# One buffer for the split keys and one for the split values, written in place by pieces, and a probability ring of three

## What was changed

Keys and values have one pair of buffers each. A piece (a chunk of 500 keys, or three value tiles) is overwritten once its last reader is done, and readers wait for pieces. The keys of batch b+2 are cast in units 19, 20, 21 and their low parts made in units 20, 21, 22. The values of batch b+1 are cast in units 18 and 21 and, in the step after, in units 0 and 3. The first keys of batch 1 are split behind the last scores of batch 0, ahead of its last exponential. The loads of keys and values move accordingly, the ring of split probabilities has three places.

```diff
-NP = 4
+NP = 3
-KH, VH = SK // 2, NT * D // 2
+V_TILES = 3
+V_PIECES, VP = NT // V_TILES, V_TILES * D
...
-        kT_hi = [sb(f"kT_hi{i}", [D, SK], F32R) for i in range(2)]
+        kT_hi = sb("kT_hi", [D, SK], F32R)
...
-        v_hi = [sb(f"v_hi{i}", [KT, NT * D], F32R) for i in range(2)]
+        v_hi = sb("v_hi", [KT, NT * D], F32R)
...
-            load_keys(2)
-            load_values(1)
...
-                    if k == 4 and b + 3 < B:
-                        load_keys(b + 3)
-                    if k == 6 and b + 2 < B:
-                        load_values(b + 2)
+                    if k == 0 and b + 2 < B:
+                        load_keys(b + 2)
+                    if k == 3:
+                        load_values(b + 1)
...
-                if d == 0:
-                    pe.wait_ge(s_kT_lo, 2 * (b + 1))
+                if i == 0:
+                    pe.wait_ge(s_kT_lo, NCH * b + c + 1)
...
-                if u == 0:
-                    pe.wait_ge(s_v_lo, 2 * (b + 1))
+                if u < NT and j % V_TILES == 0:
+                    pe.wait_ge(s_v_lo, V_PIECES * b + j // V_TILES + 1)
...
             def split_keys(b, c):
                 if c == 0:
                     act.wait_ge(s_raw_kT, 16 * (b + 1))
-                ks = slice(c * KH, (c + 1) * KH)
-                nc.scalar.copy(kT_hi[b % 2][:, ks], raw_kT[:, ks]).then_inc(s_kT_hi, 1)
+                if b:
+                    act.wait_ge(s_scores, CHUNKS * b - NCH + c + 1)
+                ks = slice(c * CH, (c + 1) * CH)
+                nc.scalar.copy(kT_hi[:, ks], raw_kT[:, ks]).then_inc(s_kT_hi, 1)
...
             def split_values(b, c):
...
+                if b:
+                    act.wait_ge(s_pv, UNITS * b - NT + V_TILES * (c + 1))
+                vs = slice(c * VP, (c + 1) * VP)
+                nc.scalar.copy(v_hi[:, vs], raw_v[:, vs]).then_inc(s_v_hi, 1)
...
+                    if b and u in (0, 3):
+                        split_values(b, 2 + u // 3)
...
-                    if u in (5, 6) and b < B - 2:
-                        split_keys(b + 2, u - 5)
-                    if u in (11, 12):
-                        split_values(b + 1, u - 11)
+                    if u in (19, 20, 21) and b < B - 2:
+                        split_keys(b + 2, u - 19)
+                    if u in (18, 21):
+                        split_values(b + 1, (u - 18) // 3)
...
+                if i == TILES - 1:
+                    for c in range(NCH):
+                        split_keys(1, c)
                 exponentials(0, i)
-                if i == 4:
-                    for c in range(2):
-                        split_keys(1, c)
...
+            for c in range(NCH):
+                split_first_keys(1, c)
             invert(0, TILES - 1)
-            for c in range(2):
-                split_first_keys(1, c)
...
-                    if u == CHUNKS and b < B - 2:
+                    if u == CHUNKS - NCH and b < B - 2:
                         mask_bias(n + TILES)
-                    if u >= 6 and u % NCH == 0:
-                        normalise(n + u // NCH - 2)
+                    if 6 <= u < CHUNKS and u % NCH == 0:
+                        normalise(n + u // NCH - 2)
+                    if b and u in (1, 4, 7):
+                        split_values(b, (u + 2) // 3)
+                    if u == 19:
+                        split_values(b + 1, 0)
+                    if u in (20, 21, 22) and b < B - 2:
+                        split_keys(b + 2, u - 20)
+                    if u == 23:
+                        normalise(n + TILES - 2)
                 normalise(n + TILES - 1)
```

More of the change, by code:

```diff
@@ L115, in xattn_ffn_kernel @@
         q_lo = [sb(f"q_lo{i}", [D, TILES, TR], F32R) for i in range(2)]
-        kT_hi = [sb(f"kT_hi{i}", [D, SK], F32R) for i in range(2)]
-        kT_lo = [sb(f"kT_lo{i}", [D, SK], F32R) for i in range(2)]
+        kT_hi = sb("kT_hi", [D, SK], F32R)
+        kT_lo = sb("kT_lo", [D, SK], F32R)
         raw_v = sb("raw_v", [KT, NT * D])
@@ L124, in xattn_ffn_kernel @@
         p_rows = {s: sb(f"p_rows{s}", [TR, SK]) for s in (2, 3, 4, 5, 6, 0, 1)}
-        v_hi = [sb(f"v_hi{i}", [KT, NT * D], F32R) for i in range(2)]
-        v_lo = [sb(f"v_lo{i}", [KT, NT * D], F32R) for i in range(2)]
+        v_hi = sb("v_hi", [KT, NT * D], F32R)
+        v_lo = sb("v_lo", [KT, NT * D], F32R)
         b_w = sb("b_w", [D, H, D])
@@ L285, in load_keys @@
                 if b:
-                    sp.wait_ge(s_kT_lo, 2 * b)
+                    sp.wait_ge(s_kT_lo, NCH * b)
                 sp.dma_start(raw_kT[:], t["ctxT"][b]).then_inc(s_raw_kT, 16)
@@ L290, in load_values @@
                 if b:
-                    sp.wait_ge(s_v_lo, 2 * b)
+                    sp.wait_ge(s_v_lo, V_PIECES * b)
                 sp.dma_start(raw_v[:], t["ctx"][b]).then_inc(s_raw_v, 16)
@@ L385, in score @@
                 o = scores[n % 2][0:TR, 0:CH]
-                nc.tensor.matmul(o, q_hi[q][:, i, :], kT_hi[q][:, ks], start=True, stop=False)
-                nc.tensor.matmul(o, q_lo[q][:, i, :], kT_hi[q][:, ks], start=False, stop=False)
-                nc.tensor.matmul(o, q_hi[q][:, i, :], kT_lo[q][:, ks], start=False, stop=True).then_inc(s_scores, 1)
+                nc.tensor.matmul(o, q_hi[q][:, i, :], kT_hi[:, ks], start=True, stop=False)
+                nc.tensor.matmul(o, q_lo[q][:, i, :], kT_hi[:, ks], start=False, stop=False)
+                nc.tensor.matmul(o, q_hi[q][:, i, :], kT_lo[:, ks], start=False, stop=True).then_inc(s_scores, 1)
             def turn(b, u):
@@ L405, in weigh @@
                 b, u = n // UNITS, n % UNITS
-                half, j, q, w = u // NT, u % NT, b % 2, n % NP
+                half, j, w = u // NT, u % NT, n % NP
                 vs, cols = slice(j * D, (j + 1) * D), TILES_OF[half] * TR
                 o = outT[half][:, 0:cols]
-                if u == 0:
-                    pe.wait_ge(s_v_lo, 2 * (b + 1))
+                if u < NT and j % V_TILES == 0:
+                    pe.wait_ge(s_v_lo, V_PIECES * b + j // V_TILES + 1)
                 if j == 0 and b:
@@ L413, in weigh @@
                 pe.wait_ge(s_p_lo, n + 1)
-                nc.tensor.matmul(o, v_hi[q][:, vs], p_hi[w][:, 0:cols], start=(j == 0), stop=False)
-                nc.tensor.matmul(o, v_hi[q][:, vs], p_lo[w][:, 0:cols], start=False, stop=False)
-                nc.tensor.matmul(o, v_lo[q][:, vs], p_hi[w][:, 0:cols], start=False, stop=(j == NT - 1)).then_inc(s_pv, 1)
+                nc.tensor.matmul(o, v_hi[:, vs], p_hi[w][:, 0:cols], start=(j == 0), stop=False)
+                nc.tensor.matmul(o, v_hi[:, vs], p_lo[w][:, 0:cols], start=False, stop=False)
+                nc.tensor.matmul(o, v_lo[:, vs], p_hi[w][:, 0:cols], start=False, stop=(j == NT - 1)).then_inc(s_pv, 1)
             def project(pair, k):
@@ L690, in split_values @@
                     act.wait_ge(s_raw_v, 16 * (b + 1))
-                vs = slice(c * VH, (c + 1) * VH)
-                nc.scalar.copy(v_hi[b % 2][:, vs], raw_v[:, vs]).then_inc(s_v_hi, 1)
+                if b:
+                    act.wait_ge(s_pv, UNITS * b - NT + V_TILES * (c + 1))
+                vs = slice(c * VP, (c + 1) * VP)
+                nc.scalar.copy(v_hi[:, vs], raw_v[:, vs]).then_inc(s_v_hi, 1)
             def take_queries(pair, k):
@@ L766, in _ @@
                 if i == 0:
-                    for c in range(2):
+                    for c in range(V_PIECES):
                         split_values(0, c)
+                if i == TILES - 1:
+                    for c in range(NCH):
+                        split_keys(1, c)
                 exponentials(0, i)
-                if i == 4:
-                    for c in range(2):
-                        split_keys(1, c)
             for b in range(B):
@@ L938, in split_first_keys @@
             def split_first_keys(b, c):
-                dve.wait_ge(s_kT_hi, 2 * b + c + 1)
-                ks = slice(c * KH, (c + 1) * KH)
-                nc.vector.tensor_tensor(kT_lo[b][:, ks], raw_kT[:, ks], kT_hi[b][:, ks], ALU.subtract) \
+                dve.wait_ge(s_kT_hi, NCH * b + c + 1)
+                ks = slice(c * CH, (c + 1) * CH)
+                nc.vector.tensor_tensor(kT_lo[:, ks], raw_kT[:, ks], kT_hi[:, ks], ALU.subtract) \
                     .then_inc(s_kT_lo, 1)
-            for c in range(2):
+            for c in range(NCH):
                 split_first_keys(0, c)
@@ L1269, in split_values @@
             def split_values(b, c):
-                pool.wait_ge(s_v_hi, 2 * b + c + 1)
-                vs = slice(c * VH, (c + 1) * VH)
-                nc.gpsimd.tensor_tensor(v_lo[b % 2][:, vs], raw_v[:, vs], v_hi[b % 2][:, vs], ALU.subtract) \
+                pool.wait_ge(s_v_hi, V_PIECES * b + c + 1)
+                vs = slice(c * VP, (c + 1) * VP)
+                nc.gpsimd.tensor_tensor(v_lo[:, vs], raw_v[:, vs], v_hi[:, vs], ALU.subtract) \
                     .then_inc(s_v_lo, 1)
             def split_keys(b, c):
```

(14 more changed lines are left out.)

## The program it belongs to

```
q, k, v = einsum(query, Wq), einsum(ctx, Wk), einsum(ctx, Wv)   # per head, D = 128 -> 64
logits  = q @ k.T / sqrt(56) + mask
out     = softmax(logits) @ v
x       = x + concat_heads(out) @ Wo
```

## The kernel as it stood

| | |
|---|---|
| median of 3 runs | 938.66 us (935.67 to 944.22) |
| profiled execution | 935.38 us, its span 933.5 us |
| TensorE (PE) busy | 883.4 us, 95% of the span |
| VectorE (DVE) busy | 671.8 us, 72% |
| ScalarE (ACT) busy | 559.0 us, 60% |
| GpSimd (POOL) busy | 556.7 us, 60% |
| chain that ended last | PE 87%, DVE 8%, POOL 2% |

### Profiler output for the unedited kernel

One profiled execution on the slowest core, in us unless ns is written; L12 is line 12 of the kernel. 1 busy time (PEld: TensorE's weight loads), 2 busy tenths in 40 slices (PEclk: granted clock), 3 DMA queues, 4 the chain that ended last, 5 costly groups with the idle time before them and its releaser, 6 DMA issues.

```text
span 933.5 us, 14594 instructions
## 1 busy us (share of the span) xinstructions
PE 883.4 (95%) x5008; PEld 757.7 (81%) x5008; DVE 671.8 (72%) x1777; ACT 559.0 (60%) x1022; POOL 556.7 (60%) x368
## 2 busy tenths in 40 slices
PE   4989999999999999999999999999988688799997
PEld 4568888988898898889889888988866367588886
DVE  5756776776677677767767776776787666699886
ACT  2656676676666576666766676675654033477664
POOL 1757485675848576765857585675612343286664
PEclk9999999999999999999999999999999898699999
DMA  6242131222212131222222131212020001010000
GB/s 179 83 155 71 54 100 40 86 75 67 67 60 89 44 99 41 93 67 67 67 67 82 44 100 39 87 41 68 9 80 1 1 1 60 1 60 29 32 1 20
DMA packets 26597, 56.61 MB, mean 61 GB/s; under 512 B 3452, under 2 KB 20588, under 8 KB 26524
## 3 DMA queue, kind: packets, MB, share of 16 engines
q1 hardware_dynamic: 25948, 54.64, 19.0%
q10 hardware_dynamic: 576, 1.05, 0.4%
HBM read 55.22 MB, written 0.46 MB: 60 GB/s over the span
## 4 chain that ended last, share of the span: by engine, by line
PE 87%; DVE 8%; POOL 2%; issue 1%; ACT 1%; DMA 1%; POOLq 0%; SPq 0%; DVEq 0%; ACTq 0%
PE pT L399 16%; PE outT L414 8%; PE outT L416 8%; PE outT L415 8%; PE scores L386 8%; PE scores L388 8%; PE scores L387 8%; PE misc L371 3%; PE misc L424 3%; PE scores L621 2%; PE misc L539 1%; PE pT L632 1%; PE pT L633 1%; PE pT L634 1%; PE scores L622 1%
## 5 line engine op out<-in xcount | busy, mean ns | idle before, releaser
L987 DVE TENSOR_TENSOR p_lo<-pT,p_hi 125x512 fp32r<-125x512 f32 (+1 forms) x384 | 239.1, 623 | 175.3 <-ACT p_hi L716 172.6
L716 ACT CAST p_hi<-pT 125x512 fp32r<-125x512 f32 (+1 forms) x384 | 203.8, 533 | 223.2 <-PE pT L399 223.0
L1286 POOL TENSOR_SCALAR bias_rows<-raw_mask 128x1500 bf16<-128x1500 uint8 x112 | 161.4, 1441 | 157.6 <-DVE min_part L969 141.5
L969 DVE CUSTOM_DVE_ANT_0 p_rows<-scores,bias_rows 128x500 f32<-128x500 f32 x336 | 224.8, 670 | 4.2 <-PE scores L388 3.3
L399 PEld LDWEIGHTS pT<-ident,p_rows 128*125 128x125 f32 x1344 | 198.5, 187 | 30.3 <-DVE p_lo L987 11.1
L399 PE MATMUL pT<-ident,p_rows 128*125 128x128 f32 x1344 | 213.9, 275 | 5.7 <-DVE p_lo L987 5.7
L1293 POOL TENSOR_SCALAR p_rows<-p_rows,inv 128x1500 f32<-128x1500 f32 x112 | 172.2, 1538 | 73.8 <-DVE inv L982 67.6
L707 ACT ACTIVATE p_rows<-p_rows,min_all 128x1500 f32<-128x1500 f32 x112 | 173.9, 1553 | 7.6 <-DVE min_all L977 7.6
L386 PE MATMUL scores<-kT_hi,q_hi 128*128 128x500 f32 x336 | 159.1, 474 | 5.7 <-DVE kT_lo L942 4.1
L414 PE MATMUL outT<-p_hi,v_hi 125*128 125x512 f32 (+1 forms) x384 | 147.1, 383 | 0.1
L416 PE MATMUL outT<-p_hi,v_lo 125*128 125x512 f32 (+1 forms) x384 | 140.5, 366 | 0.0
(11 more groups left out here) (185 smaller groups left out, 1200.5 us busy)
## 6 DMA issues: line engine op xcount, KB each, us to landing
raw_mask<-in_mask SPq DMA_DIRECT2D x112, 187.5 KB, 2.4
raw_kT<-in_ctxT SPq DMA_DIRECT2D x16, 750.0 KB, 4.3
raw_v<-in_ctx SPq DMA_DIRECT2D x16, 750.0 KB
up_raw<-in_w_up SPq DMA_DIRECT2D x4, 896.0 KB, 4.5
down_raw<-in_w_down SPq DMA_DIRECT2D x4, 448.0 KB, 5.3
w_q<-in_wqT ACTq DMA_DIRECT2D x2, 256.0 KB, 3.7
w_k<-in_wkT ACTq DMA_DIRECT2D x2, 256.0 KB, 5.1
w_vo<-in_wvT SPq DMA_DIRECT2D x1, 512.0 KB, 3.5
```

Of the source, the lines that this page charges most:

```text
L716: nc.scalar.copy(p_hi[n % NP][:, 0:cols], pT[n % 2][0:KT, 0:cols]).then_inc(s_p_hi, 1)
L969: nc.vector.tensor_tensor_reduce(out=p_rows[n % SLOTS][:, c * CH:(c + 1) * CH], in0=scores[g % 2][0:TR, 0:CH], in1=bias_rows[n % MASKS][:, ...
L987: nc.vector.tensor_tensor(p_lo[n % NP][:, 0:cols], pT[n % 2][0:KT, 0:cols], p_hi[n % NP][:, 0:cols], ALU.subtract).then_inc(s_p_lo, 1)
```

## On the chip

About level: a run takes 0.4% more time than it did.

The changed kernel takes 944.87 us (median of 20 runs, 939.08 to 949.43), the kernel before 941.08 us (20 runs, 935.67 to 944.96). The ratio is 1.004, 95% interval 1.0021 to 1.0058: slower by 2 to 5.5 us. Single runs of either kernel differ by about 10 us, and the runs with the lower mean granted clock of TensorE are the longer ones: 23 later runs of the kernel before have a median of 943.02 us where that mean is 0.972 (11 runs) and of 935.98 us where it is 0.979 to 0.981 (10 runs). From the first step to the end of step 14 the granted clock is the full one in all seven traces, but for 3.4 us in step 0 of two of them.

What follows compares the result with a forecast made beforehand. TensorE, busy 883.4 of 933.5 us, was taken to set the end, so only its waits matter. Start -3.5, odd steps +3.5, even steps +0.5 gave about +0.5 us: 938.5 us, range 933 to 945.

Steps and rivals of the forecast that it cites:

- The odd steps' ends: Ends of seven odd steps: 1.9 us of ScalarE casts, 1.07 us idle, slip about 0.8 us; 3.5 us lost in all.
- a little slack: Before the next step's second transposes: of about 0.8 us slip, 0.5 us of TensorE time taken per odd step.
- The other steps: Ends of even steps: query foldings on TensorE cover the slip; 0.5 us counted for all of them.
- The start: Low keys of batch 1: earlier VectorE split resumes TensorE 3 us sooner, perhaps fewer slow matmuls; together 3 to 4 us.
- The ring of three and the later GpSimd work: Third probability buffer removed was no limit; GpSimd's smaller pieces end before the next scores; no time entered.
- The slow end of the range: Nothing of 1.9 us hidden, fourteen steps pay about 1 us each, start gives little: 952 us; chance over 1% slower 0.14.

## Review

### Why the prediction was right in its mechanism and wrong in its sum

**Main cause of the outcome.** The kernel became slower because ScalarE, 60% busy over the span, has too little idle time where the splits were moved. A step of the cross attention is one batch in 24 units, and its units 21 to 23 hold no scores; a unit of TensorE is there 0.85 to 0.90 us long in odd steps instead of 1.54, and ScalarE has three casts of probabilities and an exponential of 1.55 us to do. The change puts the casts of three key pieces (0.51 us each from start to start) and of one value piece (0.42 us) among and in front of them, so the casts of probabilities come late, the low parts behind them too, and TensorE waits for those before its transposes. The odd steps, seven of the fifteen compared, grew from 38.27 to 38.99 us. With these four casts and the earlier one of unit 18 cut to 8 columns they were 38.37 us, with GpSimd's low parts cut in the same way 38.98 us, and with the keys alone back in two buffers and in the middle of the step 38.27 us.

**No change was forecast, 938.5 us; the kernel became slower by 0.4%** (944.87 against 941.08 us, ratio 1.0021 to 1.0058). Of the 6.4 us between forecast and measurement 2.4 are not the change's: the kernel before, with 938.66 us as the median of 3 runs, measured 941.08 over 20. Of the forecast sum of +0.5 us the traces show +3.42 us over the fifteen steps. All of its terms had the right sign; three were mis-sized, all to the same side.

- **The odd steps' ends were the step that failed.** The prediction counted 1.9 us of new casts on ScalarE, found 1.07 us of idle time for them, and got a slip of 0.8 us. Then it took off 0.3 us as "a little slack" and entered 0.5 us. The casts measured 3 x 0.51 + 0.42 = 1.95 us and the slip 0.66 us on ScalarE, so this part was nearly right. (Casts back to back start 0.37 us apart though each takes 0.48 us. So the two gaps, with casts 1.17 and 0.86 us apart, held 0.80 + 0.49 = 1.29 us and not 1.07; 1.95 less 1.29 is the 0.66.) But the slack wasn't there: before the change the low part that releases the next step's second transposes ended at 389.28 + 0.56 = 389.84 us, and they started at 389.89. After the change TensorE waits 0.30 and 0.32 us before the transposes of units 22 and 23, and 0.33 us instead of 0.12 before the next step's first ones, places that the prediction didn't look at. The price was 0.72 us, seven times: 5.0 us instead of 3.5.
- **The other steps.** 0.5 us was entered for all even steps, since TensorE folds queries there and that covers the slip. They cover most of it: 45.87 instead of 45.70 us, six times, and 0.08 us in step 14, about 1.1 us. With either the values or the keys back in the middle of the step the even steps were at 45.68 to 45.70 us: only all casts together exceed the room there.
- **The start.** A gain of 3 to 4 us was forecast, 3 us by a shorter pause of TensorE and the rest by fewer slow matmuls behind it; 3.5 was entered, and step 0 fell by 2.66 us. The pause did shrink, from 4.06 to 1.34 us: 0.3 us less than forecast, because VectorE's first split of 500 columns took 0.93 us and not 0.6. Of the rest nothing came, because the third split took 1.91 us and TensorE then waited 1.02 us for low parts of probabilities. With the ring and the order at the start alone the steps together were 2.75 us shorter than before.
- **The ring of three and the later GpSimd work cost nothing,** as said. With the ring of three but the splits in their old places odd steps were 38.27 us, as before. With GpSimd's splits made small they didn't move.
- **The slow end of the range was right in kind.** "Nothing of the 1.9 us is hidden", with "about 1 us" in each of fourteen steps, named the mechanism that won, though 1.29 of 1.95 us were hidden in odd steps; 0.72 us in seven steps and 0.17 us in six is what it cost.

Added up: -2.66 + 5.0 + 1.1 = 3.4 us, against -3.5 + 3.5 + 0.5 = 0.5 us. Whether the change moves anything behind the cross attention stays open: there the runs of one kernel differ by more than the effect, and no run isolates it.

### What to carry to other kernels

An engine that is 60% busy on average may have no room at one place of each step: before work is moved, read the idle time of the engine that is to take it in those very units, and ask whether what stands behind it releases the engine that sets the end. Here the row showed a start 0.05 us behind its release, and the whole slip was the price: where rows show no slack, none may be taken off. Work split in place can only go where its last reader is done, so single buffers force it into the thin stretch between two uses; here the values alone fit into that stretch at no cost, and the keys alone cost 0.51 us in each odd step.

### What the runs showed of the hardware that was not expected

Splits on VectorE and normalising on GpSimd lengthened each other. VectorE's splits of 500 columns at the start of the cross attention (smallest, median and largest time in ns) in the kernel after:

```profile
L947 DVE TENSOR_TENSOR kT_lo<-raw_kT,kT_hi x3: 667/932/1910, 48.6 to 50.1; 128x500 fp32r<-128x500 f32 x3
```

In order they took 0.93, 0.67 and 1.91 us. The same split took 670 to 674 ns some 27 us earlier, when GpSimd did nothing beside it. While the slow ones ran, two normalisations on GpSimd took 4.24 us together, against a mean of 1.54 us for one. The Trainium skill, page "SBUF — State Buffer", section "SBUF: two separate sides", says that VectorE instructions with two inputs in SBUF and GpSimd instructions that read SBUF take a shared pair of ports in turn, for a whole instruction. The times agree: the third split was 1.24 us longer than undisturbed, less than one normalisation. In the kernel before it was mostly GpSimd that gave way: VectorE's two splits of 750 columns took 0.99 and 0.93 us, as long as undisturbed (0.93) within 0.06 us, and three normalisations beside them took 5.94 us:

```profile
47.18 5.94 POOL L1293 TENSOR_SCALAR p_rows<-p_rows,inv 128x1500 f32<-128x1500 f32 x3
```

The subtraction with one input in PSUM, VectorE's low part of 512 columns of probabilities, took 0.69 us on the mean both beside GpSimd's work (99 of them in the kernel before) and with GpSimd idle (58 of them). No run isolates the two engines.

The length of a pause of TensorE did not alone decide its clock. Busy time by stretch (length; PE, PEld, DVE, ACT, POOL; then the granted clock, DMA share and GB/s), just behind the pause for the keys of batch 1, in the kernel before, in the kernel after, and in the kernel with only the ring and the start's order changed:

```profile
50.80:54.20 3.40, 3.40 (x13) 2.96 (x12) 1.80 (x5) 0.59 (x1) 3.31 (x3) 0.50 0.76 261
```

```profile
50.00:54.00 4.00, 2.98 (x17) 2.21 (x16) 4.00 (x8) 1.94 (x5) 4.00 (x3) 1.00 0.75 239
```

```profile
48.20:51.60 3.40, 3.40 (x11) 2.87 (x12) 3.40 (x5) 1.68 (x4) 3.40 (x2) 0.50 0.38 141
```

The pause of that third kernel, from its timeline:

```profile
48.12 0.74 PE L387 MATMUL scores<-kT_hi,q_hi 128*128 128x500 f32 x1 [1.34 <-DVE kT_lo L943]
```

Behind the idle 4.06 us the granted clock was 0.50, the level of 1.2 GHz, and a second score matmul took 0.62 us instead of 0.39. Behind 1.34 us it stayed at 1.00, the level of 2.4 GHz, in the kernel after and in four other runs; in the third kernel it fell to 0.50 for 3.4 us around the end of the same 1.34 us. What decided between them stays open. It made no difference to step 0, which took 49.60 us at the full clock and 49.54 at the half: at the full clock TensorE gets sooner to its next wait, the 1.02 us for low parts of probabilities, and at the half it does not have that wait.

A cast on ScalarE has a part that does not shrink with its columns: with 8 columns it took 0.20 us, 0.10 us from start to start, with 500 columns 0.60 to 0.63 us, 0.51 us from start to start. So a gap in a chain of casts holds about 0.1 us more work than the idle time printed in it, as the two gaps of an odd step's end did (1.29 us against 1.07).
